# Copying the f16 high part of the next pair's q in two halves, one of them earlier in ScalarE's order

## The chip, the core and the metric

The kernel runs on one core of a Trainium2 chip. The metric is the device time of one execution in microseconds (us); the time of a kernel is the median of several executions. The engines are named as the profile names them: PE is TensorE (PEld its weight loads), DVE is VectorE, ACT is ScalarE, POOL is GpSimd, SP is SyncE, which here only issues DMAs.

## The reference

Two blocks run on x of shape 32 x 256 x 256 (32 examples, 256 tokens, width 256). The first is cross attention with 16 heads of width 16 on a context of 120 rows, the second an attention without heads on the same context, whose result feeds three experts, a router and a gate:

```python
xq  = ada_ln(x, cond);  xkv = ada_ln(ctx, cond)
q   = xq @ Wq + bq;     k, v = split(xkv @ Wkv + bkv)
x1  = x + softmax(q k^T / 4) v @ Wp + bp                  # 16 heads
nx  = layernorm(x1) * gamma + beta
ev  = softmax(nx Wq' (ctx Wk')^T / 16) (ctx Wv')
c   = concat(nx, ev, cond)
r   = softmax(c @ router_W + router_b)
routed = sum_e r_e * (silu(c @ e_w1[e] + e_b1[e]) @ e_w2[e] + e_b2[e])
g   = sigmoid(silu(c @ gate_w1 + gate_b1) @ gate_w2 + gate_b2)
out = x1 + g * (routed @ out_w + out_b)
```

## The kernel before

Two examples (512 tokens) make a pair; there are 16 pairs. Each engine runs its own program, and the order of the steps in it is written out by hand in `turn_order`, which every engine walks through, taking the steps that it has a part in. A turn j holds three pairs at once: the hidden layer and output of pair j-1 (`at=-1`), the attention of pair j (`at=0`), and the first steps of pair j+1 up to its q (`at=1`). There are 16 turns: turn 0 has no pair behind it, turns 1 to 14 have all three and are built alike, turn 15 has no pair ahead. A list `FIRST` stands before them for pair 0. Waits are counted semaphores, set by `due(engine, semaphore, pair, per_pair, k)`; an engine works through its queue in order, so an instruction that waits holds up all that stand behind it.

f32 values go into f16 products as a high part and a low part. The steps around the change:

- `("q", m)` on PE makes half m (128 of the 256 features) of the next pair's q; `("q_ev", m)` on DVE (line 916) scales it, adds the bias and writes it to `x32[:, m, :]` (512 tokens, f32), and counts `d_q`.
- `q_hi` on ACT (line 680) copies both halves of x32 to f16 in `feat[:, 0]`, one instruction of 128 x 1024 elements, and counts `a_qh`.
- `q_lo` on DVE (line 921) waits for `a_qh` and writes the low part, x32 minus the high part.
- `("st", u)` on PE (line 1232) makes the scores of head pair u (16 of them) in one of two PSUM banks, `("ex", u)` on ACT (line 693) takes their exponential. From the third on, a score product waits until the exponential two before it has freed its bank.
- `("hid", m)` on PE makes block m (14 of them) of the hidden layer of pair j-1 in one of two banks; `("th", m)` on ACT (line 749) takes tanh, `("si", m)` on DVE (line 1046) multiplies, which frees the bank, `("hh", m)` on ACT (line 755) copies to f16, and `("hl", m)` on POOL (line 542) subtracts for the low part.
- `("nrm", g)` on DVE (lines 937 to 948) divides a quarter of the heads by their sums; it is four instructions and writes into x32, so it stands behind q_lo. `("pvn", g)` and `("pvd", g)` on PE are the products with the values.
- `route` is the router's softmax; its exponential on ACT is line 744.
- `stq` on SP stacks `feat` into `qst` by 12 DMAs, behind the 24 DMAs of `stk`.

Below, ex4 means the step `("ex", 4)`, hid12 the step `("hid", 12)`, and so on. The order of the steps around the change, in `turn_order`:

```python
            score(2, 3)
            hidden_unit(("hh", 9), ("hl", 9), ("route", 1), ("hid", 10))
            score(4, 5)
            hidden_unit(("th", 10))
            add("q_hi", "q_lo", at=1)
            add(("pvn", 0))
            hidden_unit(("si", 10))
            score(6)
            add(("pvd", 0))
            hidden_unit(("hh", 10), ("hl", 10), ("hid", 11))
            add(("nrm", 0))
```

Of the kernel before, what the change touches and what calls it, by code (L numbers as in the profile page):

```python
# [19 lines left out]
ACT = mybir.ActivationFunctionType  # L20
# [7 lines left out]
def due(eng, sem, pair, per_pair, k):  # L28

    value = pair * per_pair + k  # L30
    if not isinstance(value, int) or value > 0:
        eng.wait_ge(sem, value)


def program(nc, x, ctx, cond, a_wq, a_bq, a_wkv, a_bkv, a_wp, a_bp, a_wssq, a_bssq, a_wsskv, a_bsskv,
# [11 lines left out]
    KD = D // P  # L47
# [18 lines left out]
    with ExitStack() as stack:  # L66
        def sb(name, shape, dt=F32):
            return stack.enter_context(nc.sbuf_tensor(name, shape, dt))

        def sem(name):  # L70
# [5 lines left out]
            for n in ("H0", "H1", "S0", "S1", "O", "DN", "M0", "M1"))  # L76
# [40 lines left out]
        x32 = sb("x32", [P, KD, T])  # L117
        feat = sb("feat", [P, 2, KD, T], F16)
# [114 lines left out]
        ROW_SLOTS = 8  # L233
        FIRST = [("power", 0), ("power", 1), *[("norm", t) for t in range(TT + 2)], "split_ab", "tr1", "trc", ("mod_c", 0), ("mod_c", 1), "c_hi", "mod_c_lo",
                 ("mod_x", 0), ("mod_x", 1), "x_hi", "x_lo", "kv", "kv_hi", "kv_lo", ("q", 0), ("q", 1), ("q_ev", 0), ("q_ev", 1),
                 "q_hi", "q_lo", "stk", "stq", "split_n", "res", "ctr", "ct_hi", "ct_lo", "g", "g_hi", "g_lo", ("load", 0, 1)]

        def turn_order(back, ahead):
            order = []

            def add(*steps, at=0):
                if (back or at >= 0) and (ahead or at <= 0):
                    order.extend((s, 0, at) if isinstance(s, str) else (*s, at) for s in steps)

            def hidden_unit(*steps):
                add(*steps, at=-1)

            def score(*units):
                for u in units:
                    add(("st", u), ("ex", u))  # L250
# [30 lines left out]
            add(("q_ev", 1), at=1)  # L281
            score(2, 3)
            hidden_unit(("hh", 9), ("hl", 9), ("route", 1), ("hid", 10))
            score(4, 5)
            hidden_unit(("th", 10))
            add("q_hi", "q_lo", at=1)
            add(("pvn", 0))
            hidden_unit(("si", 10))
            score(6)
# [81 lines left out]
        def all_turns(eng, parts):  # L371
            run(parts, [(s, 0, 0) if isinstance(s, str) else (*s, 0)[:3] for s in FIRST], 0)
            run(parts, turn_order(False, True), 0)
            run(parts, turn_order(True, True), 1)
            for j in range(2, PAIRS - 1):
                run(parts, turn_order(True, True), j)
            run(parts, turn_order(True, False), PAIRS - 1)
            run(parts, last_order(), PAIRS)
# [34 lines left out]
        @block.sync  # L413
        def _(sp):
            for dst, src in ((st_bq, b_wq), (st_bk, b_wk), (st_bv, b_wv), (st_ow, out_w)):
                sp.dma_start(dst, src.rearrange("(k p) c -> p k c", p=P)).then_inc(ld_fold, 16)
            sp.dma_start(condr, cond).then_inc(ld_cond, 16)
            for e in range(E):
                sp.dma_start(st_w2[:, e * EC:(e + 1) * EC, :],
                             e_w2[e, :, :].rearrange("(m p) c -> p m c", p=P)).then_inc(ld_w2, 16)  # L420
            for dst, src in ((st_sq, a_wssq), (st_sk, a_wsskv)):
                sp.dma_start(dst, src.rearrange("(k p) c -> p k c", p=P)).then_inc(ld_ss, 16)
            for tiles, lo, s_ld in (([st_ev[:, :, a:b] for a, b in VCH], D, ld_ev), (st_an, 2 * D, ld_an),
                                    ([st_n[:, :, a:b] for a, b in VCH], 0, ld_n)):
                if s_ld is ld_n:
                    sp.wait_ge(setup_mm, last_ev + 1)
                for dst, src in zip(tiles, [e_w1[e, :, :] for e in range(E)] + [gate_w1]):
                    sp.dma_start(dst[:, :, 0:src.shape[1]], src[lo:lo + D, :].rearrange("(k p) c -> p k c", p=P))\
                      .then_inc(s_ld, 16)
                sp.dma_start(tiles[E][:, :, D:D + E], router_w[lo:lo + D, :].rearrange("(k p) c -> p k c", p=P))\  # L430
                  .then_inc(s_ld, 16)

            sp.wait_ge(setup_dve, len(plain) + 1)
            sp.dma_start(ab_rows.rearrange("a b c -> b a c"), ab[:, :, :]).then_inc(ab_saved, 16)

            sp.wait_ge(neg_ok, 2)
            for b in range(2):
                sp.dma_start(kst[3 * QD:3 * QD + NH, :, b * NK:(b + 1) * NK], negrow).then_inc(neg_in, 16)
            sp.wait_ge(ab_saved, 16)

            def stack_k(j, u):
                due(sp, a_kh, j, 1, 1)
                due(sp, d_kl, j, 1, 1)
                due(sp, pe_st, j - 1, STU, STU)
                if isinstance(j, int) and j == 0:
                    sp.wait_ge(const_ok, 6)
                for r in range(4):
                    for e in range(2):
                        lo = QD * r + DH * e
                        for qd, part in ((0, 0), (1, 0), (2, 1)):  # L450
                            sp.dma_start(kst[QD * qd + DH * e:QD * qd + DH * e + DH, 2 * r + e::8, :],
                                         kvx[lo:lo + DH, part, :, :]).then_inc(kst_in, 16)

            def stack_q(j, u):
                due(sp, a_qh, j, 1, 1)
                due(sp, d_ql, j, 1, 1)
                due(sp, pe_st, j - 1, STU, STU)
                for r in range(4):
                    for qd, part in ((0, 0), (1, 1), (2, 0)):
                        sp.dma_start(qst[QD * qd:QD * qd + QD, r::4, :],  # L460
                                     feat[QD * r:QD * r + QD, part, :, :]).then_inc(qst_in, 16)

            def stack_max(j, u):
                due(sp, a_mt, j, 1, 1)
                due(sp, pe_st, j - 1, STU, STU)
                sp.dma_start(qst[3 * QD:3 * QD + NH, :, :],
                             mth[:, :].unsqueeze(1).to_broadcast([NH, NP2, T])).then_inc(mst_in, 16)

            def cond_rows(j, u):
                due(sp, pe_h, j - 1, HC, HC)  # L470
                due(sp, pe_rt, j - 1, 1, 1)
                for part in range(2):
                    sp.dma_start(vw[NK:NK + 1, part, :, 0:HR], ab_rows[part, bass.ds(2 * j, 2), :].unsqueeze(0))\
                      .then_inc(ab_in, 16)

            def store(j, t):
                if t == TT - 1:
                    due(sp, g_out, j, TT, TT)
                    sp.dma_start(out_v[bass.ds(j, 1), :, :, :].rearrange("j p t f -> p (j t) f"), x1k[:, :, :])\
                      .then_inc(out_done, 16)  # L480

            all_turns(sp, {"stk": stack_k, "stq": stack_q, "mt_hi": stack_max, "cond": cond_rows, "out": store})
            sp.wait_ge(out_done, 16 * PAIRS)

# [68 lines left out]
        def _(act):  # L553
# [121 lines left out]
                    act.activation(gk[:, 0, k, :, 0:NK], M0[:, k * K2:(k + 1) * K2].rearrange("p (b n) -> p b n", b=2),  # L675
                                   ACT.Copy, scale=1 / SW).then_inc(a_g, 1)

            def q_hi(j, u):
                due(act, d_q, j, KD, KD)
                act.activation(feat[:, 0, :, :], x32[:, :, :], ACT.Copy).then_inc(a_qh, 1)  # L680

            def maxima(j, u):
                due(act, pe_mt, j, 1, 1)
# [78 lines left out]
            def gate(j, t):  # L762
                due(act, d_gp, j, TT, t + 1)
                act.activation(gp[:, :], gp[:, :], ACT.Tanh, scale=0.5).then_inc(a_gth, 1)

            all_turns(act, {"norm": normalise, "split_n": split_hidden, "load": load, "mod_x": modulate_x, "x_hi": x_hi, "mod_c": modulate_c, "c_hi": c_hi, "kv_hi": kv, "ct_hi": keys_hi,
                            "g_hi": fold_keys, "q_hi": q_hi, "mt_hi": maxima, "ex": exps, "ao_hi": normed_hi, "vw_hi": vw_hi,
                            "nx_hi": norm2, "exp2": exps2, "wt_hi": weights_hi, "route": router_exp, "th": hidden_tanh,
                            "hh": hidden_hi, "keep": keep_x1, "base": bias_base, "gate": gate})
# [3 lines left out]
        def _(dve):  # L773
# [143 lines left out]
                         .then_inc(d_q, 1)  # L917

            def q_lo(j, u):
                due(dve, a_qh, j, 1, 1)  # L920
                nc.vector.tensor_tensor(feat[:, 1, :, :], x32[:, :, :], feat[:, 0, :, :], ALU.subtract).then_inc(d_ql, 1)

            def row_max(j, u):
# [125 lines left out]
            def combine(j, t):  # L1049
# [7 lines left out]
                for n, (value, weight) in enumerate(terms):  # L1057
                    if n:
                        due(dve, d_acc, j, 5 * TT, 5 * t + n)
                    elif t:  # L1060
# [7 lines left out]

            all_turns(dve, {"split_ab": split_ab, "split_n": split_hidden, "stats": stats1, "aggr": aggregate1, "mod_c_lo": c_lo, "kv_lo": kv, 
                            "ct_lo": keys_lo, "g_lo": fold_lo, "q_ev": q, "q_lo": q_lo, "mxr": row_max, "nrm": normalise,  # L1070
                            "ao_lo": normed_lo, "x1": residual, "vw_lo": vw_lo, "ln2s": first_output_stats, "ln2x": norm2, "nx_lo": nx_lo,
                            "max2": softmax2, "w2": weights2, "wt_lo": weights_lo, "route": router, "si": hidden, "out": combine})
# [295 lines left out]
```

## Time and profile before

| | |
|---|---|
| time, median of 3 runs | 1496.58 us (1495.86 to 1499.5) |
| the profiled execution | 1496.51 us, of which its span 1494.7 us |
| PE busy | 1392.0 us, 93% |
| DVE busy | 1073.5 us, 72% |
| ACT busy | 819.4 us, 55% |
| POOL busy | 461.9 us, 31% |
| chain that ended last | PE 58%, DVE 19%, issue 11%, ACT 8% |

The span is the time between the first and the last instruction of the profiled execution. The chain that ended last follows the work back from the last instruction, at each step to what released it; "issue" in it is time in which an engine waited for nothing that the profile shows. A busy share over the whole span is an average over stages with different limits, so each stage is read by itself.

### The profile page before, as it was taken

What the parts mean: (1) busy time and instruction counts of PE and PEld (TensorE: products, weight loads), DVE (VectorE), ACT (ScalarE), POOL (GpSimd) and SP (SyncE); (2) the same over time, 40 slices, a digit from 0 to 9 for tenths busy, and PEclk for the clock granted to TensorE, in tenths of its full rate; (3) what the DMA queues carried; (4) which work ended last, traced back from release to release, by engine and by line L of the source; (5) the groups of instructions that cost most, each with busy time, mean ns of one, the idle gap of its engine ahead of it and who ended that gap; (6) DMA issues with size and microseconds to landing.
All of it is one profiled execution on the core that took longest, in us unless ns stands there. A gap on an engine that the chain in (4) does not pass through costs nothing.

```text
span 1494.7 us, 28866 instructions
## 1 busy us (share of the span) xinstructions
PE 1392.0 (93%) x10618; PEld 969.3 (65%) x10618; DVE 1073.5 (72%) x2272; ACT 819.4 (55%) x1656; POOL 461.9 (31%) x490
## 2 busy tenths in 40 slices
PE   4838799999999999999999999999999999998997
PEld 3524567676676767677676767677676767666665
DVE  3536668777787868777787868777787868776664
ACT  1235383756556483756556483756556483754542
POOL 1011241424142341424142341424243342423132
PEclk8958899999999999999999999999999999999999
DMA  9120202011010202011010202011010202010000
GB/s 274 50 62 8 50 6 53 19 32 39 21 48 12 61 5 53 18 33 40 21 48 11 62 6 52 19 33 39 19 51 10 62 5 53 19 32 19 2 16 14
DMA packets 70061, 55.05 MB, mean 37 GB/s; under 512 B 27456, under 2 KB 66688, under 8 KB 69920
## 3 DMA queue, kind: packets, MB, share of 16 engines
q1 hardware_dynamic: 52640, 38.81, 10.2%
q10 hardware_dynamic: 17280, 14.40, 3.6%
q8 instruction: 84, 1.38, 0.4%
q14 instruction: 57, 0.47, 0.1%
HBM read 23.84 MB, written 8.62 MB: 22 GB/s over the span
## 4 chain that ended last, share of the span: by engine, by line
PE 58%; DVE 19%; issue 11%; ACT 8%; POOL 2%; SPq 2%; DMA 1%; DVEq 0%; POOLq 0%; ACTq 0%
PE H L1080 21%; PE S L1080 16%; PE O L1080 6%; DVE h L1046 4%; PE DN L1080 3%; PE M L1080 3%; ACT probs L693 3%; DVE mx L928 3%; DVE acc L1062 3%; PE S L1210 2%; POOL hs L542 2%; DVE xn L987 1%; DVE stats L788 1%; ACT h L749 1%; DVE xn L944 1%
## 5 line engine op out<-in xcount | busy, mean ns | idle before, releaser
L542 POOL TENSOR_TENSOR hs<-h,hs 128x512 f16<-128x512 f32 x224 | 259.2, 1157 | 370.3 <-ACT hs L755 369.1
L1080 PE MATMUL H<-nx,w_n 128*128 128x512 f16 x1344 | 328.7, 380 | 7.2 <-DVE h L1046 7.2
L1080 PEld LDWEIGHTS H<-nx,w_n 128*128 128x128 f16 x1344 | 125.2, 98 | 132.5 <-DVE h L1046 17.1
L1046 DVE SCALAR_TENSOR_TENSOR h<-h,H 128x512 f32<-128x512 f32 x224 | 152.0, 679 | 76.1 <-ACT h L749 76.1
L755 ACT ACTIVATE hs<-h 128x512 f16<-128x512 f32 x224 | 140.8, 628 | 107.6 <-DVE h L1046 105.9
L928 DVE TENSOR_REDUCE mx<-S 128x4 f32<-128x480 f32 x256 | 155.2, 648 | 58.3 <-PE S L1210 58.1
L1080 PE MATMUL H<-wt,vw 121*128 121x256 f16 x1344 | 183.7, 272 | 0.0
L1080 PEld LDWEIGHTS H<-wt,vw 121*128 121x128 f16 x1344 | 130.8, 97 | 64.5 <-issue 0.5
L1080 PE MATMUL S<-w_ev,ct 128*120 128x512 f16 (+1 forms) x768 | 161.3, 356 | 3.8 <-DVE vw L967 0.3
L693 ACT ACTIVATE probs<-S 120x512 f32<-120x512 f32 x256 | 143.3, 594 | 30.1 <-PE S L1232 29.9
L708 ACT ACTIVATE vw<-S 120x512 f16<-120x512 f32 (+1 forms) x128 | 69.7, 545 | 159.4 <-PE S L1080 158.3
L749 ACT ACTIVATE h<-H 128x512 f32<-128x512 f32 x224 | 132.7, 592 | 40.3 <-PE H L1080 31.2
L547 POOL TENSOR_TENSOR x1k<-gp,x1k 128x256 f32<-128x256 f32 x64 | 61.1, 955 | 296.8 <-DVE gp L1067 296.8
L1080 PE MATMUL H<-w,hs 128*128 128x256 f16 x1152 | 132.6, 275 | 3.3 <-POOL hs L542 3.3
L1080 PEld LDWEIGHTS S<-w_ev,ct 128*120 128x120 f16 x768 | 93.4, 132 | 63.2 <-DVE vw L967 13.2
L1080 PE MATMUL S<-w,hs 128*128 128x256 f16 x1152 | 131.1, 273 | 0.0
L1080 PEld LDWEIGHTS H<-w,hs 128*128 128x128 f16 x1152 | 113.3, 99 | 17.2 <-POOL hs L542 3.6
L1080 PEld LDWEIGHTS S<-w,hs 128*128 128x128 f16 x1152 | 111.5, 98 | 13.7
L967 DVE TENSOR_TENSOR vw<-S,vw 120x512 f16<-120x512 f32 (+1 forms) x128 | 77.0, 612 | 38.2 <-ACT vw L708 38.2
L1232 PE MATMUL S<-qst,kst 112*120 112x256 f16 x512 | 92.8, 283 | 10.3 <-ACT probs L693 6.4
L1210 PE MATMUL S<-kst,qst 96*128 96x240 f16 x512 | 78.1, 271 | 15.1 <-DMA qst<-feat 11.7
L1232 PEld LDWEIGHTS S<-qst,kst 112*120 112x120 f16 x512 | 55.6, 133 | 55.8 <-issue 25.1
(247 smaller groups left out, 2115.5 us busy)
## 6 DMA issues: line engine op xcount, KB each, us to landing
qst<-feat SPq DMA_DIRECT2D x192, 64.0 KB, 2.0
xin<-in_x ACTq DMA_DIRECT2D x16, 512.0 KB, 4.4
out<-x1k SPq DMA_DIRECT2D x16, 512.0 KB, 2.9
kst<-kvx SPq DMA_DIRECT2D x384, 15.0 KB, 1.8
cin<-in_ctx ACTq DMA_DIRECT2D x16, 240.0 KB, 4.9
probs<-in_L_xcond_e_w SPq DMA_DIRECT2D x6, 512.0 KB, 8.8
hs<-in_L_xcond_e_w SPq DMA_DIRECT2D x4, 512.0 KB, 10.8
qst<-mth SPq DMA_DIRECT2D x16, 128.0 KB, 3.0
```

The source lines that it names most:

```text
L542: nc.gpsimd.tensor_tensor(hs[:, 1, m, :], h32[:, m % 2, :], hs[:, 0, m, :], ALU.subtract).then_inc(g_hl, 1)
L547: nc.gpsimd.tensor_tensor(x1k[:, t, :], gp[:, :], x1k[:, t, :], ALU.add).then_inc(g_out, 1)
L693: act.activation(probs[0:NK, slot(j, u), :, :], SB[u % 2][0:NK, :].rearrange("k (h t) -> k h t", h=2), ACT.Exp, scale=DH ** -0.5).then_inc ...
L708: act.activation(vw[0:NK, 0, b, lo:hi], SB[u % 2][0:NK, 0:hi - lo], ACT.Copy).then_inc(a_vw, 1)
L749: act.activation(h32[:, m % 2, :], HB[m % 2][:, :], ACT.Tanh, scale=0.5 / SH).then_inc(a_th, 1)
L755: act.activation(hs[:, 0, m, :], h32[:, m % 2, :], ACT.Copy).then_inc(a_hh, 1)
L928: nc.vector.tensor_reduce(mx[:, t, 4 * g:4 * g + 4], SB[u % 2][:, 0:4 * NK].rearrange("p (h n) -> p h n", h=4), AX_X, ALU.max).then_inc(d_ ...
L967: nc.vector.tensor_tensor(vw[0:NK, 1, b, lo:hi], SB[u % 2][0:NK, 0:hi - lo], vw[0:NK, 0, b, lo:hi], ALU.subtract).then_inc(d_vw, 1)
L1046: nc.vector.scalar_tensor_tensor(h32[:, m % 2, :], h32[:, m % 2, :], 1.0, HB[m % 2][:, :], ALU.add, ALU.mult)\
L1080: mm = nc.tensor.matmul(bank, lhsT, rhs, start=first and n == 0, stop=last and n == len(pairs) - 1)
L1210: mm = nc.tensor.matmul(SB[u % 2][:, i * K2:(i + 1) * K2], qst[0:3 * QD, p, t * P:(t + 1) * P], kst[0:3 * QD, 2 * p:2 * p + 2, b * NK:(b + ...
L1232: mm = nc.tensor.matmul(SB[u % 2][0:NK, e * LQ:(e + 1) * LQ], kst[0:3 * QD + NH, 2 * p + e, b * NK:(b + 1) * NK], qst[0:3 * QD + NH, p, b ...
```

## The change

The copy `q_hi` becomes two copies of 128 x 512 elements, one for each half of q. In a turn the first is put in front of score products 4 and 5, the second takes the old place. Each waits for its half of `d_q`, and for both products of q (`pe_q`), since `feat[:, 0]` is read by them until then. The two readers of the high part, q_lo on DVE and the stacking DMAs on SP, wait for two counts of `a_qh` in place of one.

```diff
-                 "q_hi", "q_lo", "stk", "stq", "split_n", ...
+                 ("q_hi", 0), ("q_hi", 1), "q_lo", "stk", "stq", "split_n", ...
@@ turn_order
             hidden_unit(("hh", 9), ("hl", 9), ("route", 1), ("hid", 10))
+            add(("q_hi", 0), at=1)
             score(4, 5)
             hidden_unit(("th", 10))
-            add("q_hi", "q_lo", at=1)
+            add(("q_hi", 1), "q_lo", at=1)
@@ stack_q
-                due(sp, a_qh, j, 1, 1)
+                due(sp, a_qh, j, KD, KD)
@@ scalar engine
-            def q_hi(j, u):
-                due(act, d_q, j, KD, KD)
-                act.activation(feat[:, 0, :, :], x32[:, :, :], ACT.Copy).then_inc(a_qh, 1)
+            def q_hi(j, k):
+                due(act, d_q, j, KD, k + 1)
+                due(act, pe_q, j, KD, KD)
+                act.activation(feat[:, 0, k, :], x32[:, k, :], ACT.Copy).then_inc(a_qh, 1)
@@ vector engine, q_lo
-                due(dve, a_qh, j, 1, 1)
+                due(dve, a_qh, j, KD, KD)
```

ACT's queue in a turn with all three pairs, before, from hh9 to hh10 (S0 and S1 are the two score banks, in brackets the semaphores waited for):

```order
L755 ACTIVATE hs<-h32 128x512 [waits d_h]
L744 ACTIVATE rex<-rsh 128x12 [waits d_pr,d_lg]
L693 ACTIVATE probs<-S0 120x512 [waits pe_pv,pe_st]
L693 ACTIVATE probs<-S1 120x512 [waits pe_pv,pe_st]
L749 ACTIVATE h32<-H0 128x512 [waits g_hl,pe_h]
L680 ACTIVATE feat<-x32 128x1024 [waits d_q]
L693 ACTIVATE probs<-S0 120x512 [waits pe_pv,pe_st]
L755 ACTIVATE hs<-h32 128x512 [waits d_h]
```

The same stretch of ACT's queue in the changed kernel, whose lines are numbered one or two higher:

```order
L757 ACTIVATE hs<-h32 128x512 [waits d_h]
L746 ACTIVATE rex<-rsh 128x12 [waits d_pr,d_lg]
L682 ACTIVATE feat<-x32 128x512 [waits pe_q,d_q]
L695 ACTIVATE probs<-S0 120x512 [waits pe_pv,pe_st]
L695 ACTIVATE probs<-S1 120x512 [waits pe_pv,pe_st]
L751 ACTIVATE h32<-H0 128x512 [waits g_hl,pe_h]
L682 ACTIVATE feat<-x32 128x512 [waits pe_q,d_q]
L695 ACTIVATE probs<-S0 120x512 [waits pe_pv,pe_st]
L757 ACTIVATE hs<-h32 128x512 [waits d_h]
```

A copy of half the size stands between the router's exponential and ex4, and the copy behind th10 has half the size. PE, DVE, POOL and SP have the same instructions in the same order as before.

ACT's queue in turn 0, which has no hidden layer, before, from ex2 on:

```order
L693 ACTIVATE probs<-S0 120x512 [waits pe_st]
L693 ACTIVATE probs<-S1 120x512 [waits pe_st]
L693 ACTIVATE probs<-S0 120x512 [waits pe_st]
L693 ACTIVATE probs<-S1 120x512 [waits pe_st]
L680 ACTIVATE feat<-x32 128x1024 [waits d_q]
```

And in the changed kernel:

```order
L695 ACTIVATE probs<-S0 120x512 [waits pe_st]
L695 ACTIVATE probs<-S1 120x512 [waits pe_st]
L682 ACTIVATE feat<-x32 128x512 [waits pe_q,d_q]
L695 ACTIVATE probs<-S0 120x512 [waits pe_st]
L695 ACTIVATE probs<-S1 120x512 [waits pe_st]
L682 ACTIVATE feat<-x32 128x512 [waits pe_q,d_q]
```

Here the exponentials around the first copy are all there is on ACT beside it.

## Rows read from the trace of the kernel before

**Rows 1.** Windows: length; PE, PEld, DVE, ACT, POOL busy (count); clock; DMA share, GB/s.

```profile
458.50:474.40 15.90, 15.21 (x122) 7.85 (x119) 11.21 (x21) 13.04 (x25) 4.63 (x4) 1.00 0.01 2
474.40:500.00 25.60, 25.04 (x207) 19.28 (x208) 20.15 (x47) 10.79 (x21) 4.08 (x4) 1.00 0.20 46
```

**Rows 2.** Chain that ended last, 440 to 530 us: start us, us, what.

```profile
462.44 0.95 ACT feat L680
...
463.42 1.24 DVE feat L921
...
464.69 0.55 DVE h L1046
...
466.19 1.24 DVE xn L944
...
474.44 2.81 PE S L1080 x12
```

**Rows 3.** Timeline of ACT there: start, us, instruction, [idle before, releaser].

```profile
460.01 0.21 ACT L744 ACTIVATE rex<-rsh 128x12 f32<-128x12 f32 x1
460.87 1.08 ACT L693 ACTIVATE probs<-S 120x512 f32<-120x512 f32 x2 [0.65 <-PE S L1232]
461.84 0.60 ACT L749 ACTIVATE h<-H 128x512 f32<-128x512 f32 x1
462.32 1.07 ACT L680 ACTIVATE feat<-x 128x1024 f16<-128x1024 f32 x1
...
465.27 0.63 ACT L755 ACTIVATE hs<-h 128x512 f16<-128x512 f32 x1 [1.40 <-DVE h L1046]
465.81 1.07 ACT L693 ACTIVATE probs<-S 120x512 f32<-120x512 f32 x2
...
471.40 1.04 ACT L737 ACTIVATE x1k<-x 128x1024 f32<-128x1024 f32 x1
```

**Rows 4.** Timeline of DVE there.

```profile
456.60 0.75 DVE L916 TENSOR_SCALAR x<-M,cols 128x512 f32<-128x512 f32 x1
...
463.42 1.22 DVE L921 TENSOR_TENSOR feat<-x,feat 128x1024 f16<-128x1024 f32 x1 [2.00 <-ACT feat L680]
464.56 0.68 DVE L1046 SCALAR_TENSOR_TENSOR h<-h,H 128x512 f32<-128x512 f32 x1
```

**Rows 5.** Timeline of PE there.

```profile
456.76 1.46 PE L1080 MATMUL O<-feat,w_q 128*128 128x512 f16 x6
...
465.30 1.47 PE L1080 MATMUL H<-nx,w_n 128*128 128x512 f16 x6 [0.25 <-DVE h L1046]
...
472.98 0.43 PE L1232 MATMUL S<-qst,kst 112*120 112x256 f16 x2 [0.38 <-ACT probs L693]
```

**Rows 6.** Timeline of POOL there.

```profile
460.16 1.16 POOL L542 TENSOR_TENSOR hs<-h,hs 128x512 f16<-128x512 f32 x1 [2.51 <-ACT hs L755]
465.98 1.16 POOL L542 TENSOR_TENSOR hs<-h,hs 128x512 f16<-128x512 f32 x1 [4.67 <-ACT hs L755]
...
471.57 1.16 POOL L542 TENSOR_TENSOR hs<-h,hs 128x512 f16<-128x512 f32 x1 [1.20 <-ACT hs L755]
```

**Rows 7.** Lines 680 and 755: durations in ns min/median/max, first and last start us.

```profile
L680 ACT ACTIVATE feat<-x x16: 1048/1067/1068, 88.8 to 1304.3; 128x1024 f16<-128x1024 f32 x16
...
L755 ACT ACTIVATE hs<-h x224: 612/630/662, 178.4 to 1465.2; 128x512 f16<-128x512 f32 x112
```

**Rows 8.** Who waited for whom, whole span: us in total, times, longest us.

```profile
DVE feat L921 <- ACT feat L680: 31.7, 16, 2.6
```

**Rows 9.** Timeline of turn 0, ACT, then DVE.

```profile
133.78 2.20 ACT L693 ACTIVATE probs<-S 120x512 f32<-120x512 f32 x4 [0.65 <-PE S L1232]
135.88 1.05 ACT L680 ACTIVATE feat<-x 128x1024 f16<-128x1024 f32 x1
136.82 2.19 ACT L693 ACTIVATE probs<-S 120x512 f32<-120x512 f32 x4
...
139.32 0.43 DVE L944 TENSOR_TENSOR xn<-xn,rden 128x256 f32<-128x256 f32 x1
```

**Rows 10.** Timeline of SP in front of turn 0.

```profile
102.90 7.63 SPq L460 DMA_DIRECT2D qst<-feat  x12
```

More of the change, by code:

```diff
@@ L235, in program @@
                  ("mod_x", 0), ("mod_x", 1), "x_hi", "x_lo", "kv", "kv_hi", "kv_lo", ("q", 0), ("q", 1), ("q_ev", 0), ("q_ev", 1),
-                 "q_hi", "q_lo", "stk", "stq", "split_n", "res", "ctr", "ct_hi", "ct_lo", "g", "g_hi", "g_lo", ("load", 0, 1)]
+                 ("q_hi", 0), ("q_hi", 1), "q_lo", "stk", "stq", "split_n", "res", "ctr", "ct_hi", "ct_lo", "g", "g_hi", "g_lo", ("load", 0, 1)]
         def turn_order(back, ahead):
```

## The prediction

> **What bounds the kernel now.** The page puts PE at 93% busy, so most of a turn is PE's; the question is whether the copy lies where PE waits. I read the windows of one turn first. Between 458.5 and 474.4 us PE is busy 15.21 of 15.90 us, and in the 25.6 us behind that 25.04 [rows 1]. So PE has gaps in the first stretch, small ones. The chain of waits says what sets the pace there: not PE, but the copy q_hi on ACT, then q_lo on DVE, then si10, then the division of nrm0, and on through ACT and DVE until the products of line 1080 start at 474.44 us [rows 2]. From there PE runs nearly without a gap. The reader is to see the copy on that chain with nearly its whole length, and q_lo starting 0.03 us after it ends, after DVE has stood idle for 2.00 us [rows 3, 4].
>
> Every turn looks so. DVE waited at q_lo for this copy in all 16 places, 31.7 us together [rows 8]. One of the 16 is in FIRST and one in turn 0; the other 14 are turns 1 to 14, in which the copy takes 1067 ns, the median [rows 7].
>
> **The half that stays behind th10.** A copy of 128 x 512 from f32 to f16, both in SBUF, is what hh does: 630 ns, median [rows 7]. So behind th10 there is 1.067 - 0.630 = 0.437 us less, if th10 starts when it did. q_lo starts that much earlier in each of 14 turns.
>
> **The half that moves.** It costs another 0.63 us of ACT per turn, and ACT must have that time in front of ex4. The router's exponential starts at 460.01 and lasts 0.21 us; then ACT stands idle for 0.65 us until PE's product 4 releases ex4 at 460.87 [rows 3]. Instructions of ACT that follow each other start some 0.1 us before the earlier one ends (q_hi at 462.32, th10 ends at 462.44 [rows 3]), so the half can start between 460.1 and 460.2. The instruction behind a copy of this size starts 0.54 us after it (465.27 to 465.81 [rows 3]). That makes ACT free for ex4 at 460.65 to 460.75, 0.1 to 0.2 us before product 4 is there. I take the cost as nothing; the cover is the 0.65 us wait for PE, and without it the cost is rival B. Both of its own waits are over by then: half 0 of q is in x32 at 457.35 (456.60 + 0.75 [rows 4]), the second product of q is done at 458.22 (456.76 + 1.46 [rows 5]). The same holds for the second half. A second semaphore to wait for costs nothing where both are met: ex and th wait for two and follow each other at 0.48 us (from 460.87, two exponentials later th10 at 461.84), and q_hi, with one, follows th10 at 0.48 us too [rows 3]. Behind the half in ACT's queue stand ex4, ex5, th10 and the other half; who waits for ex4 is PE with product 6.
>
> The price of two instructions for one is plain in the rows: 2 x 0.630 - 1.067 = 0.19 us of ACT time. The Trainium skill (Advanced Engine Details and Errata, section The Read-Write Bubble) says of ScalarE and VectorE that the memory's latency shows between instructions, and advises large tiles; that rule speaks against splitting, and the rows agree with it in sign. With that 0.19 us on the path in 14 turns and nothing saved, the time would come out 2.7 us above before; rival B says how much of it the order lets through.
>
> **Where the stall goes.** All behind q_lo on the chain starts with it: si10 follows on DVE (464.56 [rows 4]), si10 releases hh10 on ACT after an idle time of 1.40 us [rows 3] and hid12 on PE after 0.25 us [rows 5]; nrm0 follows si10 on DVE, si11 follows nrm0, and so on to ex12, which released product 14 on PE after a wait of 0.38 us [rows 5]. Next late could be PE itself. Its two listed waits in this stretch come to 0.25 + 0.38 = 0.63 us, more than the 0.44 that it would be asked to give back, so PE doesn't become the bound, and what is left is 0.19 us of waiting. POOL's subtractions follow hh, and move with it.
>
> One thing could be uneven: the division of nrm0 (line 944) takes 1.24 us here [rows 2], while POOL works from 465.98 to 467.14 [rows 6], but 0.43 us in turn 0 [rows 9], where POOL has no hidden layer. Since hh10 (and so POOL) and nrm0 both start from si10, they meet as before; I take no change from it. Behind 474.44 PE is busy almost throughout, on work that starts from there, so the gain stays.
>
> **Turn 0 and FIRST.** In turn 0 ACT has no gap around the copy: from 133.78 on exponentials follow each other until past 136.82 [rows 9]. There the copy takes 0.94 us from start to next start (135.88 to 136.82), and two halves 2 x 0.54 = 1.08: 0.14 us lost, once. In FIRST the second half may end up to 0.44 us sooner, but what reads it, the stacking DMAs, stands in SP's queue behind the DMAs of the keys until 102.90 us [rows 10], and the copy, started at 88.8 [rows 7], was done long before: nothing.
>
> **The sum.** 14 x 0.437 = 6.1 us less, 0.14 more: 6.0 us. Against the profiled execution of 1496.51 us that is 1490.5 us. The median of the runs shown, 1496.58, is 0.07 us from it, so the same number stands for the median. A measurement here can tell about 0.3%, 4.5 us, from no change; 6.0 us is 0.40%. Bounds of this case: with 612 ns for the half [rows 7] the gain is 14 x 0.455 = 6.4 us, and with 662 ns 5.7 us; both less 0.14. With FIRST's 0.44 on the path as well it is 6.7 us. That makes 1489.8 to 1491.0.
>
> **Rival A: PE takes part of it.** The ends of matmuls are modelled, so the 0.38 us wait at product 14 might not be time that PE can give back. Then only the 0.25 us at hid12 comes back: 14 x 0.25 - 0.14 = 3.4 us, 1493.1 us. For it speaks that PE is 96% busy in the stretch (15.21 of 15.90 [rows 1]); against it, that the chain doesn't touch PE between 462.4 and 474.4, and that both waits have a named releaser. Chance 0.08.
>
> **Rival B: the change doesn't do what it says, as the gap doesn't take the first half.** If the half starts only when ex4 would have, ex4 comes 0.54 us later, with it th10 and the second half, which ends 0.54 - 0.437 = 0.10 us later than the whole copy did. 14 x 0.10 + 0.14 = 1.6 us more, 1498.1 us. For it speaks the narrow spare of 0.1 to 0.2 us; against it, that ACT's idle time of 0.65 us is longer than a whole half. Chance 0.08. The rule on the bubble, above, points this way.
>
> **Rival C: the first half is slowed by POOL, and the kernel is slower.** The half would run from 460.1, just when POOL subtracts, 460.16 to 461.32 [rows 6]. DVE's division beside such a subtraction ended only 0.29 us after POOL did (466.19 + 1.24 = 467.43 against 467.14). If ACT's copy suffers alike, the half ends at 461.6, ex4 starts at about 461.5, 0.65 us late, and the second half ends 0.65 - 0.437 = 0.21 us later than the whole did: 14 x 0.21 + 0.14 = 3.1 us more, 1499.6 us. It decides from the point where the half lasts longer than about 1.2 us (0.63, the spare of some 0.15, and the 0.44 won): below that the gain is only eaten up. If PE's late product 6 adds to it at hid12 by its 0.25 us, it is 1503.1. Against it: the copy of line 737 on ACT takes 1.04 us at 471.40 beside POOL's subtraction from 471.57 [rows 3, 6], no more than q_hi, of the same length, takes with POOL idle (1.07 at 462.32). Chance 0.06, half of it above 1501. The Trainium skill (GPSIMD Engine Reference, section Key points) puts POOL's contention with VectorE instructions that have two SBUF inputs or run in a 2-port mode; line 944 agrees with it at 1.24 against 0.43 us, and by that rule an ACT copy isn't touched.
>
> **How the numbers follow.** Forecast 0.78, A 0.08, B 0.08, C 0.06. The predicted time is the forecast's, 1490.5 us. The range goes from 1489.5, a little below the forecast's lower bound, to 1493.5, which takes in A, and leaves out B and C and some of the forecast's edges: 0.82. Faster by over 0.3% means below 1492.0: the forecast alone, 0.78. Within 0.3%: A, B and half of C, 0.19. Slower by over 0.3%: half of C, 0.03.
>
> **What the changed profile should show.** In the timeline of a turn, a 128 x 512 copy of about 0.63 us between the router's exponential and ex4, with ACT's idle time in front of ex4 down from 0.65 to some 0.1 to 0.2 us, and ex4 as far behind the router's exponential as before (0.86 us). The second half should start 0.48 us behind th10, and DVE's wait at q_lo should fall from 2.00 to 1.56 us (some 25 us for 16 in all). PE's wait at hid12 should be gone and that at product 14 about 0.19 us. The distance from ex4 to the products at 474.44 should fall from 13.57 to 13.13 us, and the turn from 84.2 us (from 462.32 [rows 3] to 1304.3 [rows 7] in 10 turns) to 83.8. The division of nrm0 should still take 1.24 us. The prediction is wrong if the turn shrinks by much less while q_lo does come earlier (A), if ex4 comes later (B; with a half of 1.2 us or more, C), or if the division changes its length.

## The result and the profile after

The changed kernel takes 1489.95 us (median of 5 runs, 1489.56 to 1491.83), against 1496.94 us of before in the same comparison (5 runs): a ratio of 0.9953, 95% interval 0.9940 to 0.9966, 7.0 us less. A second comparison, told below, gave 0.9970 (0.9957 to 0.9983). The forecast was 1490.5 us, in a range of 1489.5 to 1493.5.

The span of the profiled execution is 1488.2 us, against 1494.7. I measure the turns by the start of one PE instruction that each has once, the transposition of the row maxima (the row with `ident,mx`). Its start in two neighbouring turns, first before and then in the changed kernel (timeline of PE; columns as in [rows 5]):

```profile
451.86 0.60 PE L1219 MATMUL M<-ident,mx 128*16 128x128 f32 x4
...
535.99 0.60 PE L1219 MATMUL M<-ident,mx 128*16 128x128 f32 x4
```

```profile
450.53 0.60 PE L1221 MATMUL M<-ident,mx 128*16 128x128 f32 x4
...
534.23 0.60 PE L1221 MATMUL M<-ident,mx 128*16 128x128 f32 x4
```

A turn has gone from 84.13 to 83.70 us. Over turns 1 to 14 the sum fell from 1176.72 to 1170.69 us: 6.03 us, or 0.43 a turn.

The timeline of ACT in the changed kernel, where [rows 3] stood before:

```profile
458.68 0.21 ACT L746 ACTIVATE rex<-rsh 128x12 f32<-128x12 f32 x1
458.80 0.61 ACT L682 ACTIVATE feat<-x 128x512 f16<-128x512 f32 x1
459.54 1.09 ACT L695 ACTIVATE probs<-S 120x512 f32<-120x512 f32 x2
460.51 0.60 ACT L751 ACTIVATE h<-H 128x512 f32<-128x512 f32 x1
460.99 0.64 ACT L682 ACTIVATE feat<-x 128x512 f16<-128x512 f32 x1
461.50 0.61 ACT L695 ACTIVATE probs<-S 120x512 f32<-120x512 f32 x1
463.51 0.63 ACT L757 ACTIVATE hs<-h 128x512 f16<-128x512 f32 x1 [1.40 <-DVE h L1048]
```

The first half lies in the old gap. It ends at 459.41, and ex4 starts at 459.54, 0.86 us behind the router's exponential, as before. The second half starts 0.48 us behind th10, as the whole copy did. DVE and PE in the same stretch:

```profile
461.66 1.23 DVE L923 TENSOR_TENSOR feat<-x,feat 128x1024 f16<-128x1024 f32 x1 [1.57 <-ACT feat L682]
462.80 0.68 DVE L1048 SCALAR_TENSOR_TENSOR h<-h,H 128x512 f32<-128x512 f32 x1
...
464.43 1.24 DVE L946 TENSOR_TENSOR xn<-xn,rden 128x256 f32<-128x256 f32 x1
```

```profile
463.11 0.60 PE L1234 MATMUL S<-qst,kst 112*120 112x256 f16 x4
463.55 1.46 PE L1082 MATMUL H<-nx,w_n 128*128 128x512 f16 x6
...
471.22 0.43 PE L1234 MATMUL S<-qst,kst 112*120 112x256 f16 x2 [0.37 <-ACT probs L695]
...
472.68 1.51 PE L1082 MATMUL S<-w_ev,ct 128*120 128x512 f16 x6
```

DVE waits 1.57 us at q_lo in place of 2.00 [rows 4]. From ex4 to the products of line 1082 it is 472.68 - 459.54 = 13.14 us, against 13.57 before. That is the 0.43 us of a turn, so all of it was won in this stretch. hid12 no longer waits, and starts 0.44 us behind the start of products 7 and 8. The 0.37 us wait at product 14 is still there.

### The profile page after: what moved, and what is told of

Read it like the earlier page. It is cut to its first block, busy times and chain, and to the rows that moved or that the text cites. A ratio compares the mean times of both kernels' runs of the same rounds, so it can differ in the third digit from the quotient of the medians.

```text
span 1488.2 us, 28914 instructions
## 1 busy us (share of the span) xinstructions
PE 1390.2 (93%) x10618; PEld 969.9 (65%) x10618; DVE 1073.5 (72%) x2272; ACT 820.6 (55%) x1672; POOL 461.8 (31%) x490
## 4 chain that ended last, share of the span: by engine, by line
PE 57%; DVE 19%; issue 11%; ACT 7%; POOL 2%; SPq 1%; ACTq 1%; DMA 0%; DVEq 0%; POOLq 0%
PE H L1082 21%; PE S L1082 16%; PE O L1082 6%; DVE h L1048 4%; PE DN L1082 3%; PE M L1082 3%; ACT probs L695 3%; DVE mx L930 3%; DVE acc L1064 3%; PE S L1212 2%; POOL hs L543 2%; DVE xn L989 1%; DVE stats L790 1%; ACT h L751 1%; DVE xn L946 1%
```

## The experiments

All were timed beside the kernel before on the chip they ran on. The turn lengths are read from each run's timeline of PE, as above.

| kernel | ratio to before, 95% interval | turn 4 to 5 | sum of turns 1 to 14 | turn 0 | from turn 15's row to the end |
|---|---|---|---|---|---|
| before | | 84.13 | 1176.72 | 73.56 | 118.5 |
| changed | 0.9953 (0.9940 to 0.9966) | 83.70 | 1170.69 | 73.69 | 118.1 |
| split only | 1.0021 (1.0011 to 1.0031) | 84.30 | 1178.47 | 73.66 | 119.6 |
| whole copy in front | 0.9962 (0.9949 to 0.9975) | 83.71 | 1170.83 | 74.34 | 118.3 |
| three quarters in front | 0.9953 (0.9941 to 0.9966) | 83.74 | 1168.87 | 74.80 | 119.4 |
| extra half in the gap | 0.9999 (0.9987 to 1.0010) | 84.14 | 1177.10 | 74.29 | 118.5 |
| three quarters, turns only | 0.9960 (0.9945 to 0.9974) | 83.54 | 1168.81 | 73.81 | 119.5 |
| changed, again | 0.9970 (0.9957 to 0.9983) | 83.71 | 1171.01 | 73.79 | 117.9 |

(Two values of the column are single turns out of line: the turns beside the three quarters' 83.74 take 83.59 and 83.54, those beside the split's 84.30 take 84.28 and 84.25.)

### The split without the move

```diff
-            add(("q_hi", 0), at=1)
             score(4, 5)
             hidden_unit(("th", 10))
-            add(("q_hi", 1), "q_lo", at=1)
+            add(("q_hi", 0), ("q_hi", 1), "q_lo", at=1)
```

> Both halves stand behind th10, where the whole copy stood; nothing is moved in front of ex4. Theory (the time that ACT needs between th10 and the end of the copy sets q_lo's start, and the gain comes from what left that place): two halves take 0.52 + 0.64 = 1.16 us there against 1.07, so q_lo starts 0.09 us later than before in 14 turns, and the kernel is 1.3 us slower than before, 1498. Rival (two short copies are of themselves better, as each half is written sooner): about 1490, as the changed kernel.

Measured: 1500.39 us against 1497.38, slower by 3.0 us, where 1.3 were expected. ACT there:

```profile
460.81 1.08 ACT L694 ACTIVATE probs<-S 120x512 f32<-120x512 f32 x2 [0.64 <-PE S L1233]
461.79 0.60 ACT L750 ACTIVATE h<-H 128x512 f32<-128x512 f32 x1
462.26 1.16 ACT L681 ACTIVATE feat<-x 128x512 f16<-128x512 f32 x2
```

Two halves take 1.16 us behind th10, 0.09 more than the whole [rows 3], and the turns 1 to 14 are 1.75 us longer in sum, 0.125 each. Of the rest of the 3.0 us, 1.0 lies behind turn 15's row in the profile, where the code is the same (below). The split by itself costs; the gain is the move's.

### The front half alone

```diff
             def q_hi(j, k):
                 due(act, d_q, j, KD, k + 1)
                 due(act, pe_q, j, KD, KD)
-                act.activation(feat[:, 0, k, :], x32[:, k, :], ACT.Copy).then_inc(a_qh, 1)
+                if k == 0:
+                    act.activation(feat[:, 0, k, :], x32[:, k, :], ACT.Copy).then_inc(a_qh, 1)
+                else:
+                    due(act, a_qh, j, KD, 1)
+                    act.activation(feat[:, 0, :, :], x32[:, :, :], ACT.Copy).then_inc(a_qh, 1)
```

> The whole copy stays behind th10 as before, and the half copy in front of ex4 is made as well, as an addition (the same values are written twice). So it measures the price of the front half alone. Theory (the wait of 0.65 us for PE covers it): as before, 1497, within 1 us; ex4 still 0.86 us behind the router's exponential, q_lo's wait still 2.00 us. Rival B (the gap doesn't take it): 0.54 us a turn, 7.6 us slower, 1504.5. Rival C (slowed by POOL's subtraction at the same time): the half takes 1.2 us or more, 1506.

Measured: 1497.55 us against 1497.38, no difference. ACT and then DVE:

```profile
461.56 0.21 ACT L750 ACTIVATE rex<-rsh 128x12 f32<-128x12 f32 x1
461.68 0.62 ACT L683 ACTIVATE feat<-x 128x512 f16<-128x512 f32 x1
462.42 1.09 ACT L699 ACTIVATE probs<-S 120x512 f32<-120x512 f32 x2
463.40 0.60 ACT L755 ACTIVATE h<-H 128x512 f32<-128x512 f32 x1
463.87 1.07 ACT L686 ACTIVATE feat<-x 128x1024 f16<-128x1024 f32 x1
...
464.98 1.23 DVE L927 TENSOR_TENSOR feat<-x,feat 128x1024 f16<-128x1024 f32 x1 [2.00 <-ACT feat L686]
```

A whole extra half leaves ex4 at 0.86 us, q_lo's wait at 2.00, and the turns 0.03 us longer (0.38 us in 14). So the gap takes the half; what the changed kernel wins comes from the shorter copy behind th10 alone. Turn 0 is 0.73 us longer. Of this 0.37 lies from ex2 to the first products of the next stage (144.63 - 134.85 = 9.78 us against 143.19 - 133.78 = 9.41), where ACT has hardly a gap; 0.33 lies ahead of ex2 (8.23 us from the row of the maxima against 7.90), where no copy of q stands.

### The whole copy in front of ex4

```diff
+            add("q_hi", at=1)
             score(4, 5)
             hidden_unit(("th", 10))
-            add("q_hi", "q_lo", at=1)
+            add("q_lo", at=1)
```

(the kernel before is the base: one copy, as there).

> The whole copy, in one instruction, stands in front of ex4, and nothing behind th10. Theory: the gap of 0.65 us covers 0.65 to 0.75 of the copy's 0.94 us step, so ex4 comes about 0.19 us late and PE's product 6 about 0.17 us late, while q_lo no longer waits for ACT at all and starts 2.0 us earlier than before. PE then sets the pace: hid12 can't start sooner than right behind product 8. About 0.56 us less per turn than before, 1488 to 1489. Rival (PE has no more to give back than the changed kernel took): 1490, or 1492.6 if ex4's 0.19 us is passed on in full.

Measured: 1491.07 us, a ratio of 0.9962; turns of 83.71 us, the changed kernel's. ACT, DVE and PE:

```profile
459.57 1.04 ACT L681 ACTIVATE feat<-x 128x1024 f16<-128x1024 f32 x1
460.52 1.06 ACT L694 ACTIVATE probs<-S 120x512 f32<-120x512 f32 x2
...
464.46 1.09 ACT L694 ACTIVATE probs<-S 120x512 f32<-120x512 f32 x2 [1.00 <-PE S L1233]
...
460.79 1.22 DVE L922 TENSOR_TENSOR feat<-x,feat 128x1024 f16<-128x1024 f32 x1
462.10 0.69 DVE L1047 SCALAR_TENSOR_TENSOR h<-h,H 128x512 f32<-128x512 f32 x1
...
460.43 0.64 PE L1241 MATMUL O<-probs,vs 120*32 120x256 f32 x8
461.15 0.43 PE L1233 MATMUL S<-qst,kst 112*120 112x256 f16 x2
...
464.04 0.60 PE L1233 MATMUL S<-qst,kst 112*120 112x256 f16 x4
464.48 1.46 PE L1081 MATMUL H<-nx,w_n 128*128 128x512 f16 x6
...
473.44 2.81 PE L1081 MATMUL S<-w_ev,ct 128*120 128x512 f16 x12 [0.27 <-ACT probs L694]
```

ex4 is 1.07 us behind the router's exponential (459.45), so 0.21 late, and product 6 starts 0.72 us behind the value products, where it took 0.57 (460.22 - 459.65 in the changed kernel). On the other side q_lo waits for nobody and si10 starts 2.65 us behind the router's exponential, against 4.55 before (464.56 - 460.01, [rows 3, 4]). Most of that lead can't be used: hid12 is already right behind product 8 (0.44 us from start to start, as in the changed kernel), and ACT now waits for PE at ex7 for 1.00 us. From hid12 to the products of the next stage it is 473.44 - 464.48 = 8.96 us, against 472.68 - 463.55 = 9.13 in the changed kernel, so 0.17 is won there: the wait at product 14 is gone, and one of 0.27 us for ACT stands ahead of those products. The late product 6 takes the 0.15 us back. The estimate of 0.56 us a turn was 0.14 too high.

### Three quarters in front of ex4

```diff
-                due(act, d_q, j, KD, k + 1)
-                due(act, pe_q, j, KD, KD)
-                act.activation(feat[:, 0, k, :], x32[:, k, :], ACT.Copy).then_inc(a_qh, 1)
+                cut = slice((0, 384)[k], (384, T)[k])
+                due(act, d_q, j, KD, KD)
+                act.activation(feat[:, 0, :, cut], x32[:, :, cut], ACT.Copy).then_inc(a_qh, 1)
```

> The copy is cut by tokens, not by features: 384 of 512 tokens of both feature halves (768 elements) in front of ex4, 128 tokens (256 elements) behind th10. Theory: a step of about 0.74 us just fits the gap, the rest of about 0.41 us lets q_lo start 0.22 us earlier than in the changed kernel; hid12 on PE is already right behind product 8 and gains nothing, but nrm0, si11, hh11 and ex12 move, and PE's 0.37 us wait at product 14 gives the 0.22 back: 3 us less than the changed kernel, 1487. Rival (hid12 is the bound, PE gives no more): 1490. Rival (the gap is overfull, ex4 is late): 1491 to 1493.

Measured: 1490.56 us, a ratio of 0.9953, no better than the changed kernel, where 3 us were expected. The turns, though, are shorter: by 0.56 us each than before, and by 0.13 than in the changed kernel. ACT and PE:

```profile
459.58 0.21 ACT L746 ACTIVATE rex<-rsh 128x12 f32<-128x12 f32 x1
459.70 0.83 ACT L682 ACTIVATE feat<-x 128x768 f16<-128x768 f32 x1
460.44 1.09 ACT L695 ACTIVATE probs<-S 120x512 f32<-120x512 f32 x2
461.41 0.60 ACT L751 ACTIVATE h<-H 128x512 f32<-128x512 f32 x1
461.89 0.43 ACT L682 ACTIVATE feat<-x 128x256 f16<-128x256 f32 x1
...
471.91 0.43 PE L1234 MATMUL S<-qst,kst 112*120 112x256 f16 x2 [0.17 <-ACT probs L695]
```

ex4 is again 0.86 us behind the router's exponential, so 768 elements just fit the gap. Product 14 waits 0.17 us in place of 0.37: the wait that the changed kernel left there is given back, by 0.20. Against that stands turn 0, 1.1 us longer than in the changed kernel, and a stretch behind turn 15's row that is 1.3 us longer. Little of the 1.1 us is the copies': from ex2 to the first products it is 143.61 - 133.97 = 9.64 us against 9.42. Another 0.21 lies ahead of ex2, and 0.42 between the start of eight transpositions on PE (160.70 us) and its next products: the transpositions took 1.80 us at a granted clock of 0.57, against 1.09 at 1.00 in the changed kernel.

### Three quarters in the turns alone

```diff
-                due(act, d_q, j, KD, k + 1)
-                due(act, pe_q, j, KD, KD)
-                act.activation(feat[:, 0, k, :], x32[:, k, :], ACT.Copy).then_inc(a_qh, 1)
+                if j < 2:
+                    due(act, d_q, j, KD, k + 1)
+                    due(act, pe_q, j, KD, KD)
+                    act.activation(feat[:, 0, k, :], x32[:, k, :], ACT.Copy).then_inc(a_qh, 1)
+                else:
+                    cut = slice((0, 384)[k], (384, T)[k])
+                    due(act, d_q, j, KD, KD)
+                    act.activation(feat[:, 0, :, cut], x32[:, :, cut], ACT.Copy).then_inc(a_qh, 1)
```

> The cut by tokens, 384 in front of ex4 and 128 behind th10, from pair 2 on; pairs 0 and 1, which are copied in FIRST and in turn 0, keep the two feature halves of the changed kernel. Theory: turns 1 to 14 are of the length that the cut by tokens showed (83.55 us against 83.70 in the changed kernel; only the copy of pair 1 differs, and that is made in turn 0), turn 0 of the length of the changed kernel (73.7): 13 or 14 x 0.15 = 2.0 us less than the changed kernel of the same chip, a ratio to before of about 0.9940. Rival (what the earlier cut lost in turn 0 was not its copy): turn 0 stays at 74.8 and the time is that of the changed kernel.

> The changed kernel, once more, beside the cut by tokens on the same chip. Theory: turns 1 to 14 of 83.70 us again, and 0.9953 of before; the stretches behind PE's pauses in turn 15 and in the output of the last pair may differ by some tenths of a us from the first profile, as the granted clock there does. Rival (the gain beyond 6.1 us in the first profile is the change's own): the span from turn 15's transposition of the maxima to the end is again 118.1 us, against 118.5 of before.

Measured on the same chip: 1490.53 us for the cut by tokens, 1492.76 for the changed kernel, before 1496.94. The intervals overlap (0.9945 to 0.9974 against 0.9957 to 0.9983), so the 2.2 us between them are likely rather than settled; the profiles say the same, with 1168.81 us for turns 1 to 14 against 1171.01, and turn 0 back at 73.8 (its copies' part at 143.33 - 133.90 = 9.43 us). Turns 1 to 14 are the shortest here together with those of the first cut by tokens. Both ratios came out above what was expected: 0.9960 where 0.9940 was, and 0.9970 where 0.9953 was, each expectation just outside the interval. Behind turn 15's row the cut by tokens had a long stretch again, 119.5 us after 119.4.

The repeat had a second question, the stretch behind turn 15's row. In turn 15 PE pauses 3.7 us for the DMA of the maxima, and hid10 follows two groups of products later; no copy of q stands there. Its six products of 128 x 512, in the kernel before, the changed kernel, its repeat, and the cut in the turns:

```profile
1382.57 2.68 PE L1080 MATMUL H<-nx,w_n 128*128 128x512 f16 x6
```

```profile
1376.52 2.34 PE L1082 MATMUL H<-nx,w_n 128*128 128x512 f16 x6
```

```profile
1377.28 2.16 PE L1082 MATMUL H<-nx,w_n 128*128 128x512 f16 x6
```

```profile
1375.06 2.77 PE L1087 MATMUL H<-nx,w_n 128*128 128x512 f16 x6
1377.62 1.42 PE L1087 MATMUL H<-wt,vw 121*128 121x256 f16 x6
```

The same instructions take 1.46 us in the turns. Windows over these products give the granted clock: 0.54 before (1382.55 to 1385.25 us), 0.66 in the repeat, 0.50 in the last kernel (columns as in [rows 1]; before, the repeat, the cut in the turns):

```profile
1382.55:1385.25 2.70, 2.70 (x10) 1.06 (x8) 1.96 (x7) 1.57 (x4) 1.15 (x1) 0.54 0.03 6
```

```profile
1377.20:1379.40 2.20, 2.20 (x10) 0.93 (x9) 1.40 (x6) 1.64 (x5) 0.58 (x1) 0.66 0.00 0
```

```profile
1375.00:1377.80 2.80, 2.80 (x9) 1.06 (x8) 2.01 (x7) 1.62 (x5) 1.16 (x1) 0.50 0.02 6
```

At 0.50 all of it ran at the lower of the clock's two levels, 1.2 of 2.4 GHz; in the other two a part of it did. The stretch from turn 15's row to the end varies between 117.9 and 119.6 us over eight profiles. From that row to the third group of score products, the one behind hid10, it is 9.17 to 10.48 us, in the same order, and from there to the end 108.8 to 109.1. So 1.3 of the 1.6 us lie in these first 10 us, and go with how much of PE's work behind its pause is done at the lower clock level: in the three longest the group right behind the pause already took 1.11 us at a granted clock of 0.50, against 0.65 to 0.97 in the others. The changed kernel's two profiles have the two shortest, 118.1 and 117.9, against 118.3 to 119.6 in the others. Whether the change helps there, and the cut by tokens harms, or it is chance isn't settled by these runs.

## Why the prediction was right, and where it missed

**The chain.** That q_hi, q_lo, si10 and nrm0 set the pace there is borne out from both sides: 0.09 us more behind th10 lengthens a turn by 0.125, 0.43 less shortens it by 0.43. It holds so far and no further: with the whole copy in front, q_lo stops waiting and the turn is still only 0.42 shorter.

**The term that carries the sum.** 14 x 0.437 = 6.1 us were forecast for turns 1 to 14, and 6.03 were measured in one pair of profiles, 5.71 in the repeat. The second half took 0.64 us where 0.630 was taken.

**The front half at no cost** (the gap, rivals B and C). Shown by the extra half: nothing. The half ended 0.13 us before ex4 started (459.41, 459.54), and by the step of 0.51 us that the second half shows (460.99 to 461.50) ACT was free 0.23 us before; the forecast said 0.1 to 0.2. Rival C falls as well: the half ran beside POOL's subtraction, which starts at 458.82 in the changed kernel, and took 0.61 us, against 0.64 for the second half, which ran with POOL idle; none of the 32 halves took over 0.65. The division of nrm0 kept its 1.24 us. The Trainium skill (GPSIMD Engine Reference, section Key points) puts POOL's contention with VectorE instructions that have two SBUF inputs or run in a 2-port mode. The trace agrees: the division, which has two, again took 1.24 us beside POOL, against 0.43 in turn 0, and ACT's copy wasn't slowed.

**Where PE gives the time back: this step missed.** The forecast was that hid12's 0.25 us wait would go and that 0.19 us would have to come out of the wait at product 14. In fact hid12 moved by the whole amount and product 14 kept its wait of 0.37. The listed 0.25 us counts from the modelled end of product 8. From start to start it was 465.30 - 464.44 = 0.86 us before ([rows 5]; the group of products 7 and 8 starts at 464.44 in the same timeline) and is 0.44 now, so hid12 had 0.42 us to give. It did no harm to the sum, as 0.43 was won and 0.42 was there; that the two are so close is chance. The step's bound of 0.63 us, though, was too low: PE had 0.42 + 0.37 = 0.79 us, and the cut in three quarters took 0.20 of what was left at product 14. It was also rival A's ground: that rival falls.

**Turn 0: this term missed.** Forecast was 0.14 us lost at the copy. From ex2 to the first products of the next stage it is 143.16 - 133.74 = 9.42 us in the changed kernel and 143.19 - 133.78 = 9.41 before. The row of four exponentials in [rows 9] hid a wait: ex4 starts at 134.90 before, while ex3, 0.49 us behind ex2 at 133.78, allowed 134.75. These 0.15 us covered the cost. Turn 0 as a whole is 0.13 us longer, and lies so ahead of the copies: from its row of the maxima (125.88 and 125.72) to ex2 it is 7.90 us before, 8.02 in the changed kernel.

**The bubble.** Two halves behind each other took 0.09 us more than the whole, and each turn became 0.125 us longer. The Trainium skill (Advanced Engine Details and Errata, section The Read-Write Bubble) says that the memory's latency shows between instructions of ScalarE and VectorE, and advises large tiles; the 0.09 us agree in sign. A second instruction cost next to nothing, 0.03 us a turn, where its engine would have waited.

**The size.** 7.0 us in the first comparison and 4.2 in the second stand on both sides of the 6.0 forecast. The turns account for 6.0 and 5.7 us of it; what is over or under lies outside them, in the stretch behind turn 15's row and in the scatter of the runs (before: 1494.96 to 1501.48 us in 14 runs). That the first median came within 0.6 us of the forecast is partly luck; that the turns gave 6.0 is not.

## What to carry to other kernels

A copy on the chain that sets the pace can be cut so that the first part fills a gap of its own engine and only the rest stays on the chain; what it is worth is the duration that leaves the chain, once in each repetition, and no more; and it is less where another engine takes over, as PE did when q_lo no longer waited. Size the first part by the gap from start to start: here 768 of 1024 elements fitted, 1024 made the next instruction 0.21 us late and gave the lead back. Measure the repetitions by one instruction that each has once, since a total of 1490 us scatters by more than the change is worth.

## What was not expected of the hardware

- Idle time that is listed for PE is counted from the modelled end of the products before. A group of four products at 256 columns took 0.60 us as a row, but the next group started 0.44 us behind its start.
- ACT's instructions overlap at their ends, so the step from one to the next is shorter than the duration: 0.74 us for a 0.83 us copy, 0.95 for one of 1.04, 0.30 for one of 0.43. The Trainium skill (ScalarE: Activation LUTs, section What ACT_TABLE_LOAD costs) gives about 93 ns of such overlap; the first two rows agree, with 0.09 each, and the third has 0.13.
- Behind a pause of 3.7 us six products of PE, the third group from the pause, took from 2.16 to 2.77 us in eight executions, against 1.46 in the turns. Their mean granted clock was 0.50 to 0.66 in the three windows above: all or a part of them ran at 1.2 in place of 2.4 GHz. With the two groups ahead of them and the one behind, this moves the end of the kernel by up to 1.3 us.
